# A graph layer: a new order at opening, junction and end, and the short row block's sums kept transposed

**Profile.** How to read it: one execution, slowest core, us unless ns; L and a number is a source line. 1 busy time by engine, 2 the same in 40 slices (tenths; PEclk the granted TensorE clock), 3 DMA queues, 4 the chain that set the end, 5 groups by cost and what they waited for, 6 DMA issues and landing times.

```text
span 446.6 us, 8053 instructions
## 1 busy us (share of the span) xinstructions
PE 433.7 (97%) x2274; PEld 216.0 (48%) x2274; DVE 265.7 (60%) x684; ACT 194.6 (44%) x418; POOL 152.2 (34%) x149
## 2 busy tenths in 40 slices
PE   8899999999999998999999999999999999999994
PEld 5355545545545454445544554544554455455441
DVE  4988889888989995445444335444444433543025
ACT  5576677766676364332233134133223213411205
POOL 4046676666672000152043135115205313510000
PEclk9999999999999999999999999999999999999999
DMA  8715532343234225114203201410320110192103
GB/s 270 276 49 120 116 100 35 108 119 99 59 82 126 95 68 140 29 28 121 46 15 87 74 15 38 123 29 23 123 44 15 38 29 15 38 130 45 31 0 115
DMA packets 37211, 34.79 MB, mean 78 GB/s; under 512 B 30287, under 2 KB 30412, under 8 KB 35006
## 3 DMA queue, kind: packets, MB, share of 16 engines
q1 hardware_dynamic: 32116, 29.63, 24.7%
q10 hardware_dynamic: 2602, 4.71, 4.7%
q0 software_dynamic: 2464, 0.11, 0.5%
HBM read 26.49 MB, written 1.38 MB: 62 GB/s over the span
## 4 chain that ended last, share of the span: by engine, by line
PE 90%; DVE 4%; DMA 2%; issue 1%; ACT 1%; SPq 1%; ACTq 0%; DVEq 0%
PE bank L898 43%; PE bank L1015 39%; PE bank L936 5%; PE bank L959 2%; DMA Hb<-in_xt_dram 2%; PE bank L967 1%; DVE whl L660 1%; DVE oh L748 1%; DVE acc L671 1%; DVE Hb L811 0%; SPq L292 0%; SPq L291 0%; ACT Hb L555 0%; DVE oh L743 0%; ACT Hb L516 0%
## 5 line engine op out<-in xcount | busy, mean ns | idle before, releaser
L898 PE MATMUL bank<-whl,XT 128*128 128x512 f16 x960 | 224.5, 379 | 1.2 <-DVE whl L660 0.9
L1015 PE MATMUL bank<-Hb 128*128 (+1 forms) x800 | 183.4, 379 | 1.7 <-ACT bank L562 1.7
L898 PEld LDWEIGHTS bank<-whl,XT 128*128 128x128 f16 x960 | 91.6, 97 | 99.5 <-issue 1.4
L1015 PEld LDWEIGHTS bank<-Hb 128*128 128x128 f16 x800 | 78.0, 98 | 87.8 <-issue 1.9
L413 POOL DMA_INDIRECT table<-code_i,table_at x76 | 76.0, 1000 | 54.3 <-issue 54.3
L743 DVE TENSOR_TENSOR oh<-iota,edges 128x768 f16<-128x768 f16 x40 | 38.3, 956 | 68.5 <-PE bank L936 68.4
L395 POOL TENSOR_TENSOR Hb<-t,Hb 128x512 f32 x30 | 42.7, 1422 | 79.2 <-ACT Hb L510 79.2
L748 DVE TENSOR_SCALAR oh<-iota,edges 128x210 f16<-128x210 f16 x240 | 66.0, 345 | 0.0
L405 POOL TENSOR_TENSOR whl<-wf,whl 128x512 f16<-128x512 f32 x24 | 28.2, 1173 | 104.2 <-ACT whl L488 104.2
L510 ACT ACTIVATE Hb<-t 128x512 f32 x30 | 18.9, 630 | 93.7 <-DVE t L686 93.7
L686 DVE SCALAR_TENSOR_TENSOR t<-bias,bank 128x512 f32<-128x512 f32 x30 | 20.6, 686 | 62.0 <-PE bank L898 62.0
(11 more groups left out here) (82 smaller groups left out, 196.9 us busy)
## 6 DMA issues: line engine op xcount, KB each, us to landing
wf<-in_w_dram SPq DMA_DIRECT2D x17, 1024.0 KB, 4.8
bias<-in_b_dram ACTq DMA_DIRECT2D x17, 256.0 KB, 3.3
Hb<-in_xt_dram SPq DMA_DIRECT2D x4, 320.0 KB, 6.3
table<-code_i,table_at POOLq DMA_INDIRECT x76
wf<-in_w_self_dram SPq DMA_DIRECT2D x4, 256.0 KB, 6.6
Hb<-in_x_dram SPq DMA_DIRECT2D x1, 1024.0 KB
out_dram<-Hb SPq DMA_DIRECT2D x4, 256.0 KB
Hb<-Hb SPq DMA_TRANSPOSE x40, 2.6
```

The costliest lines, as they stand in the source:

```text
L898: last = nc.tensor.matmul(dest[:, :], XT[:, k, xh, m * P:(m + 1) * P], whl[:, wslot, wh, k * D:(k + 1) * D], start=(k, xh, wh) == mm[0] an ...
L1015: last = nc.tensor.matmul(bank[nb][:, :], lhs[:, kb, nb * P:(nb + 1) * P], Hb[:, ds(slot + d, 1), kb, hl, :].rearrange("p a d -> p (a d)") ...
```

**Starting point.**

| what | value |
|---|---|
| time, median of 3 | 447.94 us (447.74 to 448.08) |
| profiled execution | 448.47 us, span 446.6 us, mean granted clock 0.998 |
| TensorE products (PE) | 433.7 us, 97% of the span, 2274 products |
| VectorE / ScalarE / GpSimd | 265.7 / 194.6 / 152.2 us |
| chain of waits | PE 90%, DVE 4%, DMA 2% |
| L1015, relation products, 128x512 | 800 products, 183.4 us busy |
| L967, `move` in the sort, 120 columns, stationary 126x128 | 89 products |
| DMA transposes A to AT (L313) | 40, 2.6 us from issue to landing (median) |

**Reference program.**

```python
h_self = input @ W_self.T + b_self
H_all = jnp.einsum('rod,nd->rno', W_rel, input) + b_rel[:, None, :]
msg_to_heads = H_all[rel, tails]
msg_to_tails = H_all[rel + R, heads]
agg = jax.ops.segment_sum(msg_to_heads, heads, num_segments=N) \
    + jax.ops.segment_sum(msg_to_tails, tails, num_segments=N)
y = x + jax.nn.relu(h_self + agg)
out = (y - mean(y)) / sqrt(var(y) + 1e-5)      # over the 512 features
```

**Patch.** Opening: the first 256 columns of the first quarter of x are loaded by themselves, and the first quarter of W_self from ScalarE's queue; the edge lists come after the second quarter. Junction: the first one-hot and part of the self term's evacuation go ahead of the edge codes on VectorE; the first two units' one-hots are built one group later; the accumulators go back to PSUM one by one during the last seeded groups. End: the row blocks finish in the order 0, 4 (short), 1, 2, 3; the last relation runs block by block over both directions, the short block's products first; the last block is split in two halves of 256 columns, the second one in another bank. The short block's sums are held transposed (features on partitions): H's 128x128 pieces are stationary, 113 columns of A or AT move, four products in place of one; four f32 transposes on TensorE turn the finished sums back.

```diff
+ENDS = [0, SHORT] + list(range(1, NB - 1))
+FIRST_X = 2 * P
-HOT_AT = {SORTED_AT: 0, SORTED_AT + 1: 1} | {n: u + 2 for n, u in UNIT_AT.items()}
+HOT_AT = {SORTED_AT + 1: 0, SORTED_AT + 2: 1} | {n: u + 2 for n, u in UNIT_AT.items()}
...
-            for k in range(KD):
+            sp.dma_start(x_stage[:, 0, 0:FIRST_X], xt[:, 0, 0:FIRST_X]).then_inc(x_first, 16)
+            sp.dma_start(x_stage[:, 0, FIRST_X:NP], xt[:, 0, FIRST_X:NP]).then_inc(x_in[0], 16)
+            for k in range(1, KD):
...
+            act.dma_start(wf[:, 1, 0:D], w_self[:, 0:D]).then_inc(ws_in[0], 16)
...
+            def take_acc(rnd, m):
+
+                act.wait_ge(h_t, rnd * GPR + SEEDED + m + 1)
+                nc.scalar.activation(bank[m][:, :], acc[:, m, :], ACT.Copy).then_inc(acc_in, 1)
...
+                    if n > SEEDED - NB:
+                        take_acc(rnd, n - 1 - (SEEDED - NB))
+                take_acc(rnd, NB - 1)
                 unit_out(rnd * UPR + NB - 1, NB - 1, 0)
-                for m in range(NB):
-                    act.wait_ge(h_t, rnd * GPR + SEEDED + m + 1)
-                    nc.scalar.activation(bank[m][:, :], acc[:, m, :], ACT.Copy).then_inc(acc_in, 1)
...
+                def short_products(lhs, slot, kb, hl, stop=False):
+
+                    for c in range(KD):
+                        last = nc.tensor.matmul(bank[SHORT][:, c * P:c * P + LASTP],
+                                                Hb[:, ds(slot, 1), kb, hl, c * P:(c + 1) * P]
+                                                .rearrange("p a d -> p (a d)"),
+                                                lhs[:, kb, SHORT * P:N], start=False, stop=stop,
+                                                skip_group_check=True)
+                    return last
...
+                                if nb == SHORT:
+                                    short_products(lhs, slot + d, kb, hl)
+                                    continue
...
+                def last_relation(slot, par):
...
+                    pe.wait_ge(t_in[SHORT], rnd * (R * 16) + i * 16 + 16)
+                    for d in range(2):
+                        for kb in range(NB):
+                            for hl in range(2):
+                                last = short_products((AT, A)[d][par], slot + d, kb, hl,
+                                                      (d, kb, hl) == (1, NB - 1, 1))
+                    last.then_inc(short_mm, 1)
+                    for nb in ENDS:
+                        pe.wait_ge(t_in[nb], rnd * (R * 16) + i * 16 + 16)
+                        if nb == SHORT:
...
+                            for c in range(KD):
+                                last = nc.tensor.transpose(b_a[0][0:LASTP, c * P:(c + 1) * P],
+                                                           acc[:, SHORT, c * P:c * P + LASTP], identity[:, :])
+                            last.then_inc(out_mm, 1)
+                        elif nb != LAST:
+                            products(nb, bank[nb][:, :], 0, D)
+                    pe.wait_ge(half_in, rnd + 1)
+                    products(LAST, bank[LAST][:, 0:HALF], 0, HALF)
+                    products(LAST, b_h2[:, 0:HALF], HALF, D)
```

More of the change, by code:

```diff
@@ L13 @@
 LASTP = N - (NB - 1) * P
-OUT_ROWS = [(m * P, m, 0, P) for m in range(NB - 1)]
-OUT_ROWS += [((NB - 1) * P, NB - 1, 0, LASTP // 16 * 16),
-             ((NB - 1) * P + LASTP // 16 * 16, NB - 1, LASTP // 16 * 16, LASTP)]
+SHORT = NB - 1
+ENDS = [0, SHORT] + list(range(1, NB - 1))
+LAST = ENDS[-1]
+HALF = D // 2
+OUT_ROWS = [row for m in ENDS for row in
+            ([(m * P, m, 0, P)] if m != SHORT else
+             [(m * P, m, 0, LASTP // 16 * 16), (m * P + LASTP // 16 * 16, m, LASTP // 16 * 16, LASTP)])]
 OUTS = len(OUT_ROWS)
@@ L104, with build @@
 UNIT_AT = {SEEDED - NB + u: u for u in range(NB)}
-HOT_AT = {SORTED_AT: 0, SORTED_AT + 1: 1} | {n: u + 2 for n, u in UNIT_AT.items()}
-assert SORTED_AT + 1 < min(UNIT_AT)
-def build(nc, x, xt, ends, w_self, b_self, w, b, out):
+HOT_AT = {SORTED_AT + 1: 0, SORTED_AT + 2: 1} | {n: u + 2 for n, u in UNIT_AT.items()}
+assert SORTED_AT + 2 < min(UNIT_AT)
+def build(nc, x, xt, ends, w_self, b_self, b_self_t, w, b, out):
     f32, f16, i32 = mybir.dt.float32, mybir.dt.float16, mybir.dt.int32
@@ L194, in build @@
         eps = sb("eps", [P, 1], f32)
+        bself_t = sb("bself_t", [P, KD], f32)
+        identity = sb("identity", [P, P], f32)
         most = sb("most", [1, 1], f32)
@@ L198, in build @@
         rounds_i = sb("rounds_i", [1, 1], i32)
-        stats = sb("stats", [P, NB, 6], f32)
+        stats = sb("stats", [P, NB + 1, 6], f32)
         mv = sb("mv", [P, NB, 2], f32)
@@ L211, in build @@
         ends_in = sem("ends_in")
+        x_first = sem("x_first")
+        w_first = sem("w_first")
         x_in = [sem(f"x_in{k}") for k in range(KD)]
@@ L214, in build @@
         bself_in = sem("bself_in")
+        bself_t_in = sem("bself_t_in")
+        identity_done = sem("identity_done")
+        short_mm = sem("short_mm")
         w_in = [sem("w_in0"), sem("w_in1")]
@@ L256, in build @@
         acc_in = sem("acc_in")
+        half_mm = sem("half_mm")
+        half_in = sem("half_in")
         acc_ev = sem("acc_ev")
@@ L263, in build @@
         o_done = sem("o_done")
-        FIN = [(what, m) for m in range(NB) for what, m in
-               [("y", m)] + ([("rstd", m - 1), ("shift", m - 1)] if m else []) + [("stats", m), ("mv", m)]]
-        FIN += [("rstd", NB - 1)]
+        FIN = [(what, m) for m in ENDS[:-1] for what in ("y", "stats", "mv", "rstd", "shift")]
+        FIN += [(what, LAST) for what in ("y0", "stats0", "y", "stats", "mv", "rstd")]
         def fin_at(rnd, what, m):
@@ L389, in _ @@
             pool.memset(before_m[0:1, :], -1.0).then_inc(const_done, 1)
+            pool.memset(identity[:, :], 0.0).then_inc(const_step, 1)
+            pool.wait_ge(const_step, 6)
+            pool.affine_select(out=identity[:, :], in_=identity[:, :], compare_op=ALU.not_equal, fill=1.0,
+                               base=0, pattern=[[1, P]], channel_multiplier=-1).then_inc(identity_done, 1)
             reg = rounds_loop(pool)
@@ L451, in split_w, with x_high, w_self_high @@
                                      ACT.Copy, scale=W_SCALE).then_inc(w_hi, 1)
-            for k in range(KD):
-                act.wait_ge(x_in[k], 16)
-                nc.scalar.activation(XT[:, k, 0, :], x_stage[:, k, :], ACT.Copy, scale=X_SCALE)\
+            def x_high(k, low, high):
+                nc.scalar.activation(XT[:, k, 0, low:high], x_stage[:, k, low:high], ACT.Copy, scale=X_SCALE)\
                     .then_inc(x_hi, 1)
+            def w_self_high(k):
                 act.wait_ge(ws_in[k], 16)
@@ L459, in _ @@
                                      scale=W_SCALE).then_inc(x_hi, 1)
+            act.wait_ge(x_first, 16)
+            x_high(0, 0, FIRST_X)
+            w_self_high(0)
+            act.wait_ge(x_in[0], 16)
+            x_high(0, FIRST_X, NP)
+            for k in range(1, KD):
+                act.wait_ge(x_in[k], 16)
+                x_high(k, 0, NP)
+                w_self_high(k)
                 if k == 1:
                     act.dma_start(bias[:, 0, :], b[0:1, :].to_broadcast([P, D])).then_inc(b_in[0], 16)
-            act.wait_ge(w_in[0], 16)
             for k in range(KD):
+                if k == 0:
+                    act.wait_ge(w_first, 16)
+                if k == KD // 2:
+                    act.wait_ge(w_in[0], 16)
                 split_w(0, k)
@@ L580, in _ @@
                 act.wait_ge(xn_in, rnd * 32 + 32)
-                for m in range(NB):
+                for m in ENDS:
                     rows = P if m < NB - 1 else LASTP
@@ L585, in _, with root @@
                 act.wait_ge(eps_done, 1)
[L587 to L592, removed]
+                def root(m):
                     rows = P if m < NB - 1 else LASTP
@@ L595, in _, with keep @@
                     nc.scalar.activation(sd[0:rows, m:m + 1], mv[0:rows, m, 1:2], ACT.Sqrt,
[L596 to L605, removed]
+                                         bias=eps[0:rows, :]).then_inc(sd_done, 1)
+                def keep(m):
+                    if m == SHORT:
+                        return
+                    act.wait_ge(fin_step, fin_at(rnd, "y", m))
+                    nc.scalar.activation(acc[:, m, :], bank[m][:, :], ACT.Copy).then_inc(acc_ev, 1)
+                act.wait_ge(h_t, rnd * GPR + GPR + NB)
+                act.wait_ge(half_mm, rnd + 1)
+                nc.scalar.activation(b_h2[:, 0:HALF], bank[LAST][:, HALF:D], ACT.Copy).then_inc(half_in, 1)
+                act.wait_ge(short_mm, rnd + 1)
+                nc.scalar.activation(acc[:, SHORT, :], bank[SHORT][:, :], ACT.Copy).then_inc(acc_ev, 1)
+                for m in ENDS[:-1]:
+                    rows = P if m < NB - 1 else LASTP
+                    root(m)
+                    act.wait_ge(fin_step, fin_at(rnd, "shift", m))
```

(176 more changed lines are left out.)

43 lines of the change are left out of this document (19 added, 24 removed).

**Effect.** Slower: a run takes 1.2% more time than it did.

The changed kernel took 453.52 us (452.84 to 453.83, 4 runs) against 448.01 us (447.74 to 448.29, 4 runs) for the kernel before: 1.0118 times as long, with a 95% interval of 1.0105 to 1.0131. The forecast was 442.4 us. The span grew from 446.6 to 451.6 us, and the mean granted clock fell from 0.998 to 0.992.

What follows compares the result with a forecast made beforehand. TensorE, busy for 97% of the span, was taken as the bound. Terms -4.6 (gaps), -2.2 (short block), +1.3 (wait), +1.2 (transposes) and -1.2 (tail) made -5.5 us, from 447.94 to 442.4 us, range 439.0 to 446.6 us.

Steps and rivals of the forecast that it cites:

- The step on the short block: Relations' short block: four 113-column products, 50 ns each, replace one at 200 ns against 216 ns; 2.2 us off.
- The step on the opening and the junction: Opening and junction behind it: smaller first load, loads on two queues, one-hot taken early; 2.3 us off together.
- The strongest way to the other side: Long runs of 113-column products: weight loads, about 70 ns each, don't keep up; 10 us more, about 454.8 us; slower 0.09.
- The later one-hots and the copies spread over the seeding: TensorE's gaps ahead of the relations: later one-hots 0.8 us off, copies spread over the seeding 1.5 us off.
- The wait for the last transpose ahead of the last relation: Start of the last relation: the short block needs the last unit's transpose, so TensorE stands 1.3 us.
- The f32 transposes back: Four transposes of the short block's sums in TensorE's stream, estimated to add 1.2 us.
- The tail: Behind the last product: residual and statistics on half a row block, one store for two; 1.2 us off.

**Why the prediction was wrong.**

The forecast was 442.4 us and faster; the kernel took 453.52 us, slower than the 448.01 us of the kernel before. Two steps failed, by 5 to 6 us each; the other terms came within 1 us of the forecast.

**The step on the short block, the main cause.** It said that four 113-column products at 50 ns replace one 512-column product at 216 ns, and so take 2.2 us off. The 50 ns were right wherever nothing else limits: 40 products in 2.00 us in straight-line code. What failed is the step from a short burst to a long run inside a loop. In the loop the slot of H is a register's value, so each of the 80 pieces of H that the short block loads per relation needs an address of its own, and the program has an instruction for it ahead of each product. The first 29 of 40 products in a row go at 50 ns, the other eleven at about 121 ns: 2.8 us for a run, with 0.71 in place of 0.55 us for the unit products behind it, where ten products took 2.16 us before. Six relations took 37.93 us each in place of 37.28 us: 3.9 us lost where 1.9 us (6 x 20 x 16 ns) were to be won. With TensorE's loop alone written out, so that the addresses are constants, the same products ran in 2.00 us and the kernel took 446.78 us, 6.7 us less, of which 5.8 us lie in the six relations. With the old layout put back in the short block alone it took 447.83 us. So the layout in the loop is the main cause.

The trace shows how. An address instruction takes 32 to 51 ns, and in a run of 40 one starts every 124 ns, which is the pace of products at which TensorE's sequencer can feed the engine there. While wide products run, 216 ns apart, it gets ahead: 18 of the 40 address instructions had run when the first narrow product started. Products at 50 ns use up that lead by the 29th, and from the 30th on each starts 0.09 to 0.10 us behind its own address instruction. Where twelve wide products split the 40 into 24 and 16, the instructions are the same and nothing is lost (1.20 and 0.80 us). What fills the 124 ns beside the address instruction itself isn't shown. The Trainium skill, "TensorE: Matmul & The Clock Gate", section "Architectural detail: the array is 16× 32×32, not 1× 128×128", gives TensorE a queue of 64 places; the lead here, 18 products or 36 entries if their weight loads count, stayed below that, and no run shows what bounds it.

The same page of the Trainium skill, section "Back-to-back issue gap", gives N / 2.4 + 2.5 ns for an isolated product of N columns at full clock, and about 81 ns for sustained pairs of a weight load and a product of 128 columns. The formula makes 49.6 ns of 113 columns, an estimate from that page. The trace agrees with the formula, in sustained pairs too, and not with the 81 ns: 80 pairs of 113 columns in a row took 4.17 us, and twelve of 128 columns in the self term took 0.83 us with the last one's own 0.22 us through the array, 56 ns apart.

**The step on the opening and the junction.** It said that a smaller first load, loads on two queues and an early first one-hot take 2.3 us off; 2.85 us came on. The opening gave 0.9 us as meant (0.3 to 1.0 us in the profiles of the other kernels that have it unchanged). The junction lost 3.8 us: taking one wait away (the first one-hot) put the edge codes, five operations that ran from 14.27 to 15.90 us before and from 20.11 to 21.73 us now, and a dearer evacuation of the short block (1.12 us and a scaling in place of some 0.6 us) ahead of work that others wait for. VectorE was nearly full there before, busy for 3.94 of the 4 us from 16 to 20 us, and the prediction counted waits of TensorE without asking what VectorE had to give up. ScalarE's load of the second bias waits for all five self evacuations (the self term's sums copied out of PSUM by VectorE), the last of which moved from 21.55 to 23.68 us, and TensorE stood 3.3 us. After that wait the granted clock fell to 0.5 for a while, which cost some 1.5 us more (two groups of the sort took 4.3 us against 2.8 us with the loop written out, at the same wait and a full clock). The 3.3 us and the 1.5 us, less the 1.1 us that TensorE waited there before, are the 3.8 us. With the five code operations alone moved behind the evacuations the wait was 1.7 us, the clock stayed at 1.0 and the kernel took 449.88 us, 3.6 us less than with the whole change.

**The strongest way to the other side,** weight loads that don't keep up in long runs of 113-column products, was priced at 454.8 us, close to the 453.52 us measured, with about 70 ns for each product. The 70 ns do appear as the mean of a run of 40 in the loop (2.8 us by 40), but only for 240 of the 640 products, and not through the weight loads that it named: with the loop written out, the same loads keep up. That the sum came near is chance, since the other half of the loss came from the junction. The chance of 0.09 for slower was too small: the burst it rested on was of four products only, and the change made runs of 40.

**What held.** The later one-hots and the copies spread over the seeding gave 2.6 us (2.3 us forecast). The wait for the last transpose ahead of the last relation was 1.3 us, as forecast. The f32 transposes back took 0.44 us in TensorE's chain (1.2 us forecast). The tail gave 0.4 us in place of 1.2 us: from the residual's start to the end of the normalisation it went from 3.10 us (440.32 to 443.42) to 2.36 us (445.72 to 448.08), but what follows, mostly the last store, of 128 rows in one piece, went from 3.18 to 3.52 us. With the edge codes moved and the same end, the last residual to the end took 5.3 us in place of 5.8 us, so the gain is 0.4 to 1.0 us by the profile.

With both faults mended, TensorE's loop written out and the edge codes moved behind the evacuations, the kernel took 444.17 us, inside the range that was given (439.0 to 446.6 us). Most of the 1.8 us still missing to 442.4 us lies ahead of the relations: in that run the unit products behind the first relation products started at 169.63 us against 172.62 us before, 3.0 us earlier where 4.6 us had been counted, and TensorE still waits 1.7 us at the junction.

**What to carry to other kernels.**

When one wide product is cut into several narrow ones inside a hardware loop, count the instructions that make addresses for each: here a product with an address instruction came every 124 ns, which a 216 ns product hides and a 50 ns product doesn't, and a burst of a few in the profile doesn't show it; look for the longest run that the change makes, and write the loop out or put wide products between. A wait that is removed by moving work earlier on an engine that is full only moves: follow the work that is displaced to who waits for it, through in-order queues as well, such as a load that holds up the engine that issues it.

**What the runs showed of the hardware.**

TensorE's sequencer runs ahead of the engine, and its own pace shows only when the lead is gone. With an address instruction ahead of each product it put one out every 124 ns; with a lead of 18, the first 29 products of 113 columns still followed each other every 50 ns, and the next eleven every 121 ns. Without address instructions 80 such products in a row, each with its own weights, took 4.17 us.

A wait of TensorE may cost more than its length, and not in every run. Behind 3.3 us of waiting in the changed kernel the granted clock fell to 0.5 (1.2 GHz), and 2 us held six products in place of twelve; its four runs had mean clocks of 0.992 or 0.993. With the loop written out, the wait was the same 3.3 us, and in the profiled execution the clock stayed at 1.0. With the old layout and a wait of 2.7 us, five of ten runs had a mean clock of 0.995 or less and took about 2 us longer than the others. The mean over a run doesn't tell it alone: runs of the kernel before had 0.995 to 0.999 and all took 447.7 to 448.7 us. In the three kernels where a wait there was 1.7 us or shorter, none of the 14 runs was apart from the others: each kernel's runs lay within 0.8 us.
